# Products that nobody reads at places 10 and 12 of each chunk of a recurrent kernel

### Which function is being tuned?

```python
# layer one: modulated projection, then a feed-forward in blockwise FP4
out = einsum('bsi,io->bso', x * ys, weight) * d
h = silu(fp4(out) @ fp4(w_gate).T) * (fp4(out) @ fp4(w_up).T)
x = x + fp4(h) @ fp4(w_down).T
# layer two: a recurrence over the 1,024 tokens, then 32 experts, the top one kept
x_proj = einsum('bli,ig->blg', x, Wk)
def step(c, h, xp_t):
    f, o, g = split(xp_t + h @ Wr, 3)
    c_new = c * sigmoid(f) + (1 - sigmoid(f)) * tanh(g)
    h_new = sigmoid(o) * tanh(c_new)
logits = hs @ router_w.T + router_b
y = relu(relu(hs @ w1[e] + b1[e]) @ w2[e] + b2[e])   # e = argmax(logits)
x = x + y
```

### What does the change do?

In every chunk from chunk 1 on, TensorE runs the two unread products at places 10 and 12 too. They write the bank mm_c, so at place 10 TensorE waits until ScalarE has copied that bank's products of this chunk, which it does at place 60 of the chunk before.

```diff
                     idle(mm_c, 2)
+                elif 1 <= c and s in (10, 12):
+                    if s == 10:
+
+                        pe.wait_ge(xp_ready, 3 * (c + 1))
+                    idle(mm_c, 2)
                 if n < CH:
```

### What does the profiler show before the change?

One profiled execution on the slowest core, in us unless ns is written; L12 is line 12 of the kernel. 1 busy time (PEld: TensorE's weight loads), 2 busy tenths in 40 slices (PEclk: granted clock), 3 DMA queues, 4 the chain that ended last, 5 costly groups with the idle time before them and its releaser, 6 DMA issues.

```text
span 1772.0 us, 100043 instructions
## 1 busy us (share of the span) xinstructions
PE 1584.8 (89%) x41013; PEld 1287.5 (73%) x41013; DVE 1208.0 (68%) x8715; ACT 938.3 (53%) x6699; POOL 11.5 (1%) x12
## 2 busy tenths in 40 slices
PE   2799899999989999998999999899999989999897
PEld 1467677777777777777777777777777777777676
DVE  8677676766767676676767667576676767667564
ACT  1255555555555555555555555555554555555453
POOL 2000000000000000000000000000000000000000
PEclk9999899999999999999999999999999999999998
DMA  5000000000000000000000000000000000000000
GB/s 196 7 4 9 4 4 10 4 13 4 13 4 4 12 4 13 4 13 4 4 13 4 13 4 13 4 4 12 4 13 4 12 4 4 9 7 4 6 4 9
DMA packets 9579, 20.98 MB, mean 12 GB/s; under 512 B 1536, under 2 KB 7712, under 8 KB 8864
## 3 DMA queue, kind: packets, MB, share of 16 engines
q1 hardware_dynamic: 9120, 14.58, 2.4%
HBM read 12.48 MB, written 2.10 MB: 8 GB/s over the span
## 4 chain that ended last, share of the span: by engine, by line
PE 76%; ACT 10%; DVE 9%; issue 4%; DMA 0%; SPq 0%; DVEq 0%
PE gates L352 62%; ACT so L640 6%; DVE h L884 6%; ACT tc L644 4%; PE mm_c L327 3%; PE mm_a L308 2%; PE mm_b L308 2%; PE mm_c L308 1%; PE mm_a L341 1%; PE mm_c L341 1%; PE mm_b L341 1%; PE mm_a L276 1%; PE turn_b L400 1%; PE turn_b L482 1%; PE turn_b L421 0%
## 5 line engine op out<-in xcount | busy, mean ns | idle before, releaser
L352 PEld LDWEIGHTS gates<-h,wr_h 128*128 128x128 f16 x36864 | 993.5, 96 | 410.4 <-DVE h L884 403.4
L352 PE MATMUL gates<-h,wr_h 128*128 128x32 f16 x36864 | 1094.3, 177 | 135.7 <-DVE h L884 119.6
L636 ACT ACTIVATE fold<-gates 128x6 f32<-128x6 f32 x2048 | 283.9, 177 | 622.0 <-PE gates L352 621.9
L875 DVE TENSOR_TENSOR_SCAN cells<-fold 128x10 f32<-128x10 f32 x2048 | 284.7, 178 | 331.9 <-ACT fold L636 327.3
L884 DVE SCALAR_TENSOR_TENSOR h<-so,tc 128x2 f16<-128x2 f32 x2048 | 259.9, 160 | 187.4 <-ACT tc L644 162.2
L644 ACT ACTIVATE tc<-cells 128x2 f32<-128x2 f32 x2048 | 296.4, 196 | 0.0
L640 ACT ACTIVATE so<-gates 128x4 f32<-128x4 f32 x1024 | 177.2, 173 | 126.9 <-PE gates L352 0.9
L669 ACT ACTIVATE hist<-h 128x8 f16<-128x8 f16 x1024 | 231.3, 226 | 0.4 <-DVE h L890 0.4
L887 DVE COPY fold<-cells 128x4 f32<-128x4 f32 x1024 | 169.3, 165 | 0.0
L890 DVE TENSOR_TENSOR h<-h 128x4 f16<-128x4 f32 x1024 | 166.0, 162 | 2.1 <-issue 2.1
L885 DVE SCALAR_TENSOR_TENSOR h<-so,tc 128x4 f32<-128x4 f32 x1024 | 159.6, 156 | 0.0
(11 more groups left out here) (159 smaller groups left out, 1129.8 us busy)
## 6 DMA issues: line engine op xcount, KB each, us to landing
w_s<-in_w SPq DMA_DIRECT2D x2, 2048.0 KB, 13.7
xt_s<-in_xt SPq DMA_DIRECT2D x16, 128.0 KB, 2.5
x_s<-in_x SPq DMA_DIRECT2D x16, 128.0 KB, 2.1
out<-y_s SPq DMA_DIRECT2D x16, 128.0 KB, 2.0
wq_s<-in_w_gu SPq DMA_DIRECT2D x3, 384.0 KB, 6.0
wr_s<-in_wr SPq DMA_DIRECT2D x1, 768.0 KB, 8.1
wk_s<-in_wk SPq DMA_DIRECT2D x1, 768.0 KB, 9.3
wq_s<-in_w_down SPq DMA_DIRECT2D x2, 352.0 KB, 8.3
```

The lines of the kernel that those rows point to most:

```text
L352: return pe.matmul(sums[:, :, lane * B:(lane + 1) * B], wr_h[:, w, k, g * D + m * P:g * D + (m + 1) * P], h16[:, s % 2, piece, k].unsqueez ...
L636: act.activation(fold[:, m * B:(m + 1) * B].rearrange("p b i q -> p b (i q)")[:, :, 4:7], gates[:, m, col:col + 3 * B].rearrange("p (q b) ...
L875: v.tensor_tensor_scan(cells[:, m * B:(m + 1) * B].rearrange("p b i -> p (b i)"), half[:, :, 0], half[:, :, 1], 0.0, ALU.subtract, ALU.mul ...
```

### What were the times without the change?

| what | value |
|---|---|
| time, median of 3 runs (lowest to highest) | 1773.31 us (1771.5 to 1773.34) |
| profiled execution, its time | 1773.68 us |
| profiled execution, its span | 1772.0 us |
| TensorE matmuls, busy | 1584.8 us, 89% |
| VectorE, busy | 1208.0 us, 68% |
| ScalarE, busy | 938.3 us, 53% |
| mean granted clock of TensorE | 0.98 |
| gate products (L352) in the chain that ended last | 62% of the span |
| TensorE idle ahead of gate products, until VectorE wrote the state (L884) | 119.6 us, 553 times |
| ten-microsecond windows with a granted clock under 0.99 (start, us), first steps to last | 190, 200, 210, 310, 510, 520, 720, 730, 780, 790, 930, 1140, 1150, 1250, 1350, 1450, 1460, 1740, 1750 |

### Did it help?

New time over old: 0.9976, so close to no change.

The changed kernel takes 1768.09 us (median of 12 runs, 1767.66 to 1768.79), the kernel before 1772.64 us (median of 12 runs beside it, 1771.49 to 1773.34). The ratio is 0.9976, with a 95% interval from 0.9967 to 0.9985: 4.55 us less. The profiled execution after took 1767.66 us, the shortest of its runs, with a span of 1765.9 us. That of before took 1773.68 us, longer than any of the 12, with a span of 1772.0 us. So the two traces differ by 6.1 us, more than the medians.

A forecast was written before the change was run, and what follows sets the result against it. Bound by its chain of 1,024 recurrent steps, 62% of the span being TensorE's gate products; falls of 6 x 0.45 + 0.9 + 1.34 = 4.9 us, of which 4.6 taken off, gave 1768.7 us, range 1766.6 to 1771.8.

The forecast's parts named there:

- The falls behind places 10 to 12 go, for 4.6 us: Chunks from 2 on: filling the gaps at places 10 and 12 removes nearly all clock falls there, taking 4.6 us off.
- Six falls at about 0.45 us, one at 0.9, one at 1.34, 4.9 in all: Cost of clock falls behind places 10 to 12 in eight of fourteen chunks: 6 x 0.45 + 0.9 + 1.34 = 4.9 us.
- Chunk 1 stays about as it is: Chunk 1, at the lower clock from place 6: added products cost some tenths each and bring the clock back a little earlier.
- At 1.2 GHz an added pair overfills its gap by about 0.3 us: Added products at the lower clock overfill the gap by about 0.3 us, twice in each of eight chunks.
- the way to slower: Falls stay as often, through place 11 and lighter places ahead; added products overfill at 1.2 GHz: 1778 us; slower 0.04.
- the gap of 0.29 us left at place 11: Idle gap left unfilled at place 11, no wider than at places 32 and 49, behind which the clock fell once.
- A few hundredths at place 12 for the added work: Place 12, where the router's short products follow the added ones: a delay of at most a few hundredths.
- Both places were credited with the gain: Removing the gaps at places 10 and 12 together was expected to end nearly all falls, for 4.6 us.

### Why was the prediction right, and where a step of it missed?

The main cause of the gain is that TensorE's clock no longer falls to 1.2 GHz behind places 10 to 12. Before, it fell there in eight of chunks 2 to 15, and the steps at places 12 to 15 were 4.5 us longer for it in the trace; after, it fell there in none. What shows the cause: with the products at place 10 alone the kernel took 1768.15 us and had no fall there; with the products at place 12 alone it kept six falls and took 1772.26 us; with such pairs at places 32 and 49 of chunks 1 to 14 instead (56 products in place of 60) it kept seven and took 1772.21 us. Beside these three the kernel before took 1773.17 us. The falls are counted in one profiled execution of each kernel.

Point by point:

- *The falls behind places 10 to 12 go, for 4.6 us.* They went, all eight, and the medians are 4.55 us apart. The predicted 1768.7 us is 0.6 us above the measured 1768.09, as it starts from 1773.3 us, the median of three runs; the median of twelve is 1772.64.
- *Six falls at about 0.45 us, one at 0.9, one at 1.34, 4.9 in all.* The six took 0.42 to 0.45 and the second longest 0.90. The longest was mis-sized: of the 1.32 us in chunk 10, 0.30 belong to a delay at place 13 of that chunk that is still there after the change, at a granted clock of 1.00. The sum was 4.5 us and not 4.9. The prediction took 4.6 of its 4.9, as an allowance that no row sizes, and the traces give 4.5 here and 0.62 in chunk 1, counted from an execution of before that was 1 us longer than its median. So the mechanism held, and that 4.6 and 4.55 lie so close is in part luck.
- *Chunk 1 stays about as it is: added products cost some tenths each and bring the clock back a little earlier.* The time missed: chunk 1 took 105.12 us before and 104.50 after. Places 2 to 9 are empty there, and the clock was at its lower level from place 5 on before and from place 4 on after. But behind the products at place 10 it came back by place 12, and the gate-up products at places 13 and 14, which cost 0.35 and 0.38 us before, cost nothing. That it came back earlier was right, and worth more than the prediction gave it. In the three kernels with pairs of 512 columns at place 10 the lower level ended at 204.4 to 207.2 us, in the other five at 209.4 to 212.4. The timeline of TensorE after, chunk 1, places 10 to 13:

```profile
202.62 1.14 PE L352 MATMUL gates<-h,wr_h 128*128 128x32 f16 x36 [0.55 <-DVE h L889]
203.60 1.01 PE L482 MATMUL mm_c<-wr_h 128*128 128x512 f16 x2
204.40 1.17 PE L352 MATMUL gates<-h,wr_h 128*128 128x32 f16 x36
...
207.05 0.59 PE L482 MATMUL mm_c<-wr_h 128*128 128x512 f16 x2
...
208.66 0.68 PE L308 MATMUL mm_a<-wgu_t,oq_t 128*128 128x256 f32 x2
```

- *At 1.2 GHz an added pair overfills its gap by about 0.3 us.* That was the way to slower. At place 10 of chunk 1 the step from 202.62 took 1.78 us, 0.16 over a full-clock step, half of that price. With the products at place 12 alone the pair there ran at the lower level and its step took 1.96 us, 0.34 over, which is near it. But the case didn't come: the gap of 0.29 us left at place 11 didn't keep the falls.
- *A few hundredths at place 12 for the added work.* The step there took 1.62 us; it cost nothing.
- *Both places were credited with the gain.* Filling place 10 alone gave all of it. The prediction left open which place does it.

The added pair took 1.01 us at the lower level against 0.59 at the upper, 0.21 us more for each product. The Trainium skill, "TensorE: Matmul & The Clock Gate", section "Wait — 56ns, not 53.3ns?", states 426.7 ns from one product of 512 columns to the next at 1.2 GHz and 215.7 at 2.4, that is 0.21 us more for each. The traces agree.

Left open: which quantity decides whether the clock falls. TensorE's idle time summed over places 10 to 12 doesn't order the runs: with the products at place 12 alone 0.84 us is left (0.55 and 0.29) and six chunks fell, with products of 64 columns at both places 1.11 us is left (0.48, 0.29 and 0.34) and two fell. The medians stand in the same order (1772.26 and 1769.42 us). What does differ is where falls begin, told from the start of the step at place 12. In the kernel before they began from 0.2 us ahead of it to 1.5 behind it (eight falls). With products of 64 columns at place 10 alone it was from 0.1 ahead to 1.3 behind (five), with the products at place 12 alone from 0.1 ahead to 0.8 behind (six), and with products of 64 columns at both places from 0.1 ahead to 0.1 behind (two); with pairs at places 32 and 49, six of the seven began up to 1.4 behind it and one 2.6. So a chunk may be hit or spared by when its places 10 to 12 come round, and work there may narrow the stretch in which it can be hit. That is a reading of the traces, and no run tests it.

### What carries over to other kernels?

Where a program is bound by a chain of short steps, look in the trace for a drop of the granted clock and read the places ahead of it: here the cost showed up two to five steps behind the empty place, in work that no longer fitted its gap. Try the first light place before the last: here work without a reader at one place of 64 was worth 0.26%, and the same work two places later nothing measurable. What a fall costs is decided by the work that runs during it: in these traces a step with an empty place was only 0.07 to 0.08 us longer at 1.2 GHz, a step with float32 products of 0.68 us 0.35 to 0.38.

### What did the hardware show that was not expected?

- Very little work was enough to remove most of the falls: two products of 64 columns at each of the two places shortened the gaps by 0.07 and 0.05 us and left two falls where the kernel before had eight (1769.42 us against 1773.17). At place 10 alone they left five, in an execution that was longer than its median, and gained nothing measurable (1771.28 us against 1772.46).
- A single empty place, made at place 6 of the changed kernel with 0.55 us of idle time and neighbours that leave 0.22, never made the clock fall in fourteen chunks (1768.14 us).
- Chunks with the same work are treated unlike: before, the clock fell in chunks 2, 4, 6 and 8 and not in 3, 5, 7 and 9; with products at place 12 alone, or at places 32 and 49, it was the other way round. The Trainium skill, "TensorE: Matmul & The Clock Gate", section "What's actually happening", says that what watches TensorE's activity runs free of the program. The traces agree so far as equal chunks fare differently and the pattern moves with small shifts of the chunks.
